# Moving part of the late expert weights' reload from the start of the expert phase into attention

## What was changed

Three parts of the late weights are loaded during attention by GpSimd's queue, once its splits are over: 17 pieces when the values of units 0 to 7 have been used (`v_head` is free), 16 when the scores of unit 13 are done (`stack1`), 16 when those of unit 14 are (`stack2`). Each piece is 256 floats on 128 partitions, 131 kB. The remaining 39 of 88 pieces (5.1 MB) are loaded in one transfer at the start of the expert phase. For this `v_head`, `stack1` and `stack2` are allocated first behind the first half of `w_all`, and GpSimd waits for the three loads before its part of attention ends. The count that the first late tile waits for stays 80 (row numbers and four loads).

```diff
--- before.py
+++ after.py
@@ -83,6 +83,9 @@
 NEAR_Q = 32 + 2 * REACH
 NEAR_W = P + 2 * REACH
 STACK = 2 * 2 * T
+
+LATE_ENDS = [n // PIECE for n in (VHEAD * VROW + HD, VHEAD * VROW + HD + STACK, VHEAD * VROW + HD + 2 * STACK)]
+LATE_PIECES = E // 2 * 2 * GK // PIECE
 CONSTS = ["anti", "tri", "iota8", "steps", "tile_after", "token_rows"]
 
 
@@ -716,7 +719,7 @@
     link(eng.tensor_scalar(past[:, :, 0], past[:, :, 0], float(E - 1), None, ALU.min))
     link(eng.tensor_copy(mem["tile_expert"][:], past[:, :, 0]))
     link(eng.tensor_scalar(past[:, :, 0], past[:, :, 0], float(1 - E // 2), 0.0, ALU.add, ALU.max))
-    link(eng.tensor_scalar(past[:, :, 0], past[:, :, 0], 1.0, 16.0 * (E // 2), ALU.min, ALU.mult))
+    link(eng.tensor_scalar(past[:, :, 0], past[:, :, 0], 1.0, 16.0 * 4, ALU.min, ALU.mult))
     link(eng.tensor_scalar(past[:, :, 0], past[:, :, 0], 16.0, None, ALU.add))
     link(eng.tensor_copy(mem["tile_loads"][:], past[:, :, 0]))
 
@@ -858,7 +861,14 @@
                     pool.dma_start(mem["w_split"][slot].rearrange("c p f -> p c f"), mem["w_all"][:, at:at + 2 * GK].bitcast(FP32)
                                    .rearrange("p (c f) -> p c f", f=PIECE)).then_inc(sem["w_stored"], 16)
                     pool.wait_ge(sem["w_stored"], 16 * (slot + 1))
-            pool.wait_ge(sem["w_late"], 16)
+
+            pool.wait_ge(sem["values_added"], NU // 2 * STEPS)
+            load_late(mem, sem, pool, 0, LATE_ENDS[0])
+            pool.wait_ge(sem["scores_ready"], 2 * STEPS * (NU - 2))
+            load_late(mem, sem, pool, LATE_ENDS[0], LATE_ENDS[1])
+            pool.wait_ge(sem["scores_ready"], 2 * STEPS * (NU - 1))
+            load_late(mem, sem, pool, LATE_ENDS[1], LATE_ENDS[2])
+            pool.wait_ge(sem["w_late"], 16 * 4)
             pool.wait_ge(sem["sums_set"], 16 + 16 * B)
 
         def maxT_slot(u):
@@ -1118,6 +1128,12 @@
 
 
 
+def load_late(mem, sem, queue, first, end):
+
+    late = mem["w_all"][:, E // 2 * 2 * GK:].bitcast(FP32).rearrange("p (n f) -> p n f", f=PIECE)
+    queue.dma_start(late[:, first:end], mem["w_split"].rearrange("s c p f -> p (s c) f")[:, first:end]).then_inc(sem["w_late"], 16)
+
+
 def phase_experts(nc, io, mem, sem, out):
 
 
@@ -1176,10 +1192,7 @@
         @block.gpsimd
         def _(pool):
 
-            for e in range(E // 2, E):
-                pool.dma_start(w_all[:, e * 2 * GK:(e + 1) * 2 * GK].bitcast(FP32).rearrange("p (c f) -> p c f", f=PIECE),
-                              mem["w_split"][e - E // 2].rearrange("c p f -> p c f"))\
-                    .then_inc(sem["w_late"], 16)
+            load_late(mem, sem, pool, LATE_ENDS[2], LATE_PIECES)
             for t in range(NTILE):
                 pool.wait_ge(sem["y_ready"], t + 1)
                 if t:
@@ -1563,10 +1576,11 @@
             mem["ones"] = carve([P // 2], FP32).bitcast(BF16)
             mem["tile_after"] = mem["w_gu"][0:1, E * GK - NTILE:]
             mem["steps"] = mem["w_gu"][:, E * GK - NTILE - NT:E * GK - NTILE]
-            keep([("bias_qk", [P, BQ], FP32), ("bias_q0", [P, HALF], FP32), ("near", [96, 4, 2 * NEAR_W - REACH], BF16), ("anti", [96, 32], BF16),
+
+            keep([("v_head", [P, VHEAD * VROW + HD], FP32), ("stack1", [P, STACK], FP32R), ("stack2", [P, STACK], FP32R),
+                  ("bias_qk", [P, BQ], FP32), ("bias_q0", [P, HALF], FP32), ("near", [96, 4, 2 * NEAR_W - REACH], BF16), ("anti", [96, 32], BF16),
                   ("tri", [P, P], BF16), ("iota8", [P, E], FP32), ("rise_pick", [P, 3], FP32),
-                  ("v_head", [P, VHEAD * VROW + HD], FP32), ("v_tail", [P, (NT - VHEAD) * VROW + HD], FP32),
-                  ("stack0", [P, STACK], FP32R), ("stack1", [P, STACK], FP32R), ("stack2", [P, STACK], FP32R)])
+                  ("v_tail", [P, (NT - VHEAD) * VROW + HD], FP32), ("stack0", [P, STACK], FP32R)])
             mem["stacks"] = [mem[f"stack{b}"][:].rearrange("p (w h t) -> p w h t", w=2, h=2) for b in range(NBUF)]
             keep([("rowmax", [P, 2, 2, 2, QT, 2], FP32), ("negmax", [P, HU * QT], FP32), ("maxT", [HU * QT, 2, P], FP32R)])
             phase_project(nc, io, mem, sem)
```

## The computation

```python
def attn(x, Wq, bq, Wk, bk, Wv, bv, Wo, bo, et_gate, is_gate, time_bias):
    # Q, K, V = x @ W.T + b, split in 16 heads of 16
    scores = einsum('bhqd,bhkd->bhqk', Q, K) / sqrt(16)
    idx = clip(arange(T)[None] - arange(T)[:, None] + 62, 0, 124)
    scores = scores + sigmoid(et_gate) * time_bias[idx] + is_gate
    return (softmax(scores) @ V) @ Wo.T + bo

def ffn(x, w_router, w_gate, w_up, w_down):
    probs = softmax(xf @ w_router.T)
    topw, topi = top_k(probs, 2)
    topw = topw / sum(topw)
    hidden = silu(xf @ w_gate[e].T) * (xf @ w_up[e].T)     # every expert e
    return sum_e combine[:, e] * (hidden @ w_down[e].T)

xn = layernorm(x)
x = x + attn(xn, ...) + ffn(xn, ...)
```

## Baseline

| what | value |
|---|---|
| median of 3 runs | 1469.39 us (1467.82 to 1473.15) |
| profiled execution: its time, its span | 1467.52 us, 1465.5 us |
| TensorE busy | 1379.4 us (94%) |
| granted TensorE clock, mean | 0.976 of full |
| last scores of attention, first rows' transpose of the experts, first gate and up product | 896.28, 905.70, 907.50 us |
| end of GpSimd's last weight split | 815.08 us |
| issue of the four late loads (L1180) | 906.12 us, 5.44 us of issue |
| TensorE waits for rows `xs`, 905 to 950 us | 9.2 us in 2 waits |
| TensorE waits for the rows of maxima, `stack<-maxT`, 300 to 900 us | 11.3 us in 8 waits, the longest 3.4 us |

### Its profile

The page is one execution under the profiler, slowest core; times in us unless marked ns, Lnnn a source line. Parts: engine busy times, 40 slices in busy tenths (PEclk is TensorE's granted clock), DMA queues, the critical chain, the costliest instruction groups (busy, mean ns, idle before and its releaser), DMA issues. The chain is left out here.

```text
span 1465.5 us, 34047 instructions
## 1 busy us (share of the span) xinstructions
PE 1379.4 (94%) x12852; PEld 921.7 (63%) x12852; DVE 1078.1 (74%) x2539; ACT 911.8 (62%) x1329; POOL 455.8 (31%) x388
## 2 busy tenths in 40 slices
PE   5899999999999999999899997799999999999987
PEld 4655344444434444444344434799999999999986
DVE  6687899999889989999899920366566566566544
ACT  5542676777667767777677785355555555555544
POOL 4500202115777753243345201122222222222212
PEclk9998899999999999999999998899999999999999
DMA  6873333364533446568646003965565565565678
GB/s 206 242 180 125 47 51 47 104 162 110 96 75 87 100 86 154 164 164 230 176 146 154 6 10 89 349 156 148 155 158 149 155 158 150 157 157 148 154 185 258
DMA packets 205631, 207.02 MB, mean 141 GB/s; under 512 B 86190, under 2 KB 176768, under 8 KB 204322
## 3 DMA queue, kind: packets, MB, share of 16 engines
q1 hardware_dynamic: 177106, 131.57, 37.1%
q0 software_dynamic: 28368, 73.29, 16.7%
HBM read 136.01 MB, written 68.79 MB: 140 GB/s over the span
## 5 line engine op out<-in xcount | busy, mean ns | idle before, releaser
L1019 ACT ACTIVATE probs<-sc 128x1024 f32<-128x1024 f32 x512 | 522.9, 1025 | 210.2 <-PE sc L939 155.1
L576 DVE CUSTOM_DVE_ANT_0 biased<-sm,bias_qk 128x512 bf16<-128x512 f32 x536 | 348.2, 688 | 35.4 <-PE sm L565 29.0
L1211 PE MATMUL gu<-w_all,x_hi 128*128 x1136 | 291.9, 329 | 1.8 <-DVE x_lo L1314 1.1
L923 PE MATMUL sc<-stack 64*128 64x512 f32 x1024 | 259.2, 503 | 12.4 <-DMA stack<-maxT 11.3
L923 PEld LDWEIGHTS sc<-stack 64*128 64x128 f32 x1024 | 96.2, 185 | 221.3 <-issue 186.3
L1187 POOL DMA_INDIRECT sum_dram<-ys,row_of x71 | 110.6, 1557 | 399.0 <-ACT ys L1287 379.0
L573 DVE TENSOR_REDUCE rowmax<-sm 128x1 f32<-128x512 f32 x354 | 227.8, 685 | 5.9 <-PE sm L565 0.9
L565 PE MATMUL sm<-stack 62*128 62x512 f32 x948 | 207.5, 433 | 8.2 <-DVE rowmax L573 7.4
L1211 PEld LDWEIGHTS gu<-w_all,x_hi 128*128 128x128 f32 x1136 | 201.8, 190 | 2.4 <-issue 2.4
L1327 DVE TENSOR_TENSOR h_lo<-ht,h_hi 128x384 fp32r<-128x384 f32 x142 | 72.5, 552 | 157.3 <-ACT h_hi L1280 157.3
L1211 PE MATMUL gu<-w_all,x_lo 128*128 x568 | 184.0, 324 | 0.0
(11 more groups left out here) (187 smaller groups left out, 1984.5 us busy)
## 6 DMA issues: line engine op xcount, KB each, us to landing
wd_raw<-w_dn_in SPq DMA_DIRECT2D x142, 384.0 KB, 3.7
stack<-qk_dram SPq DMA_DIRECT2D x192, 128.0 KB
qk_dram<-w_gu SPq DMA_DIRECT2D x32, 512.0 KB, 4.5
w_raw<-w_gu_in POOLq DMA_DIRECT2D x8, 1408.0 KB, 7.0
w_split<-w_all POOLq DMA_DIRECT2D x4, 2816.0 KB, 11.1
w_all<-w_split POOLq DMA_DIRECT2D x4, 2816.0 KB, 24.1
xs_dram<-w_gu POOLq DMA_DIRECT2D x18, 512.0 KB, 3.3
xs<-xs_dram SPq DMA_DIRECT2D x71, 128.0 KB, 3.1
```

The source lines that it names most:

```text
L576: return nc.vector.tensor_tensor_reduce(biased, bank, table, 1.0, LOWEST, ALU.add, ALU.max, to)
L923: last = nc.tensor.matmul(sc[:, 2 * hp + s, :], stacks[buf][rows, 1, hp, P * i:P * i + P], stacks[buf][rows, 0, hp, HALF * half:HALF * hal ...
L1019: nc.scalar.activation(probs[:, step % 2, 2 * hp:2 * hp + 2, :], sc[:, 2 * hp:2 * hp + 2, :], ACT.Exp, scale=1.0 / SCALE_INV).then_inc(sem ...
L1211: last = nc.tensor.matmul(gu[:, 2 * j + which, 0:IC], x[:, k, :], w_all[:, bass.ds(e * (2 * GK) + at, IC)], start=(i == 0), stop=(i == 3 * ...
```

## Expected

TensorE was taken to set the end from the first expert tile on, losing time where rows come late. Savings of 6.8 + 3 - 0.5, about 9.3 us, gave 1460.0 us, range 1454.5 to 1465.5.

## On the chip

Faster: a run takes 0.55% less time than it did.

The changed kernel took 1462.39 us (median of 20 runs, 1453.14 to 1475.88), the kernel before 1468.4 us over the 20 runs beside them. The ratio is 0.9945 (95% interval 0.9926 to 0.9964): 8 us less by the ratio, with an interval of 5 to 11 us, and 6 us by the medians. The profiled execution after took 1453.14 us with a span of 1451.1 us, near the lower end of its runs, so the difference of the two profiles, 14.4 us, is larger than the typical one, and the first thing to do is to split it.

A forecast was written before the change was run, and what follows sets the result against it.

The forecast's parts named there:

- The second stall with its slow clock: TensorE's 4.60 us wait for rows at 939.27, early in the expert phase: should vanish whole, saving 6.8 us.
- The first stall gets shorter by 3 us: TensorE's 4.64 us wait at 925.55: rows should land near 922, not 925.5, with the clock recovering sooner, saving 3 us.
- The early loads cost about 0.5 us in attention: Three loads during attention could delay rows of maxima at the last change of unit, by up to 1 us; summed as 0.5.
- The strongest way to the other side: Early loads delay the last attention units by several microseconds; both tiles' rows queue behind the single large transfer, keeping both stalls: 1473 us.

## Afterwards

### Why the prediction was right, and in which step it was not

The main cause: before, the rows of the third and the fourth expert tile came while the 11.5 MB reload of the late weights ran, and TensorE waited 4.64 and 4.60 us for them; with 5.1 MB left at that place the second wait is gone. From the first rows' transpose to the hidden transposes of the fourth tile TensorE took 44.87 us before and 38.34 us after, 6.53 us less, in a kernel that became 0.55% faster (8 us by the ratio, 6 by the medians; 0.36 to 0.74%, so that it became faster is shown, and that it did so by over 0.5% is not). With the early loads kept and the whole late half loaded again at the old place the stretch took 45.14 us and the kernel 0.9990 of the time before: moving the traffic away is what gains, and not anything that happens in attention.

- **The second stall with its slow clock is worth 6.8 us and vanishes whole: right.** After the change the tile that had taken 13.69 us takes 6.86. The price of a stall is more than its 4.6 us of idle time: in the 6.85 us after the rows came the granted clock was 0.67 before (939.27 to 946.12) and 0.64 after the one stall that is left, and 1.00 in the next 6.87 us. At full clock the work between two rows' transposes takes 6.87 us, all of it busy. The prediction had read the slow clock from 920 to 925 us, at 0.83; TensorE was idle for 4.1 of those 5 us, and the slow work came behind them, at 0.66 (925.55 to 932.40).
- **The first stall gets shorter by 3 us: wrong.** It was 4.60 us after for 4.64 before, and the rows came 19.97 us after the first rows' transpose, for 19.85. The step took the rows to land when all traffic asked for, 5.1 MB of late weights and 1.2 MB of rows and down weights, had moved at 400 GB/s, 16 us after 907. The bytes were right: 19.97 us at the measured 319 GB/s are 6.4 MB. The rate was too high, as in the first five microseconds the transfers were only getting under way (127 GB/s from 898.4 to 903.4 after, 99 GB/s from 905 to 910 before). And the rows do not wait for the end of the load: in the kernel before they came as soon, with 6.0 of the 11.5 MB of its load still to move. They wait for the 0.8 MB of down weights ahead of them on their own queue, which gets 64 to 74 GB/s beside a late load (1.08 and 1.26 MB in 17 us), so how much of the load is left behind the rows made no difference to them. What makes the difference is whether it ends in time. When TensorE was ready for the rows, 15.4 us after the first rows' transpose, the 5.1 MB load was still running, and when they came it had just about ended (5.01 of its 5.11 MB had moved). With 3.0 MB of it the stall was 0.43 us, and without any it was gone and the stretch took 31.15 us.
- **Why the rows' queue gets so little:** over 17 us after the change the late load's queue and the rows' queue sent 1232 and 1293 packets, but of 4 kB and of 1 kB. The Trainium skill, page "DMA: Bandwidth & Descriptors", section "Queues, rings and completion order", says that each DMA engine takes turns between its queues by whole packets, typically of 9 to 17 descriptors. If the packets that the profile counts are those, equal numbers are to be expected while both queues have work, and the trace agrees within 5% here (before the change 1372 and 1098, within 25%). No run changed a packet's size, so this stays an argument.
- **The early loads cost about 0.5 us in attention, by late rows of maxima: not so, they cost nothing.** Attention's last two units, beside which they ran, took 80.06 us after the change and 80.08 before, and TensorE did not wait for rows of maxima there; it was 97% busy at a clock of 1.00. With the early loads and the old reload together the kernel took 0.9990 (0.9963 to 1.0016) of the time before, the same as with only the new places of attention's operands (0.9989).
- **The strongest way to the other side, both stalls kept behind the single large transfer, 1473 us:** half of it came true, as the first stall stayed; the second did not.
- **The sum:** 6.8 + 3 - 0.5 = 9.3 us became 6.8 + 0 - 0. The forecast of 1460.0 lies 2.4 us below the measured 1462.39, about the size of the missing 3 us. That the time fell into the range says little for the steps: the range is 11 us wide and would have held it with either step about the first stall.

In the two profiles attention also ended 7.0 us earlier after the change (892.93 for 899.94), which would seem half of the gain. It is neither the placement of the operands nor the early loads. With the new places alone the kernel took 0.9989 (0.9961 to 1.0017) of the time before, and all of the 7.0 us but 0.02 had arisen before 812.87 us, while the first early load was issued at 828.16. In the profiles of five kernels with these places, which do the same until GpSimd's last split, attention ended at 892.93, 898.45, 899.86, 904.77 and 906.81 us. What differs between them is at least in part how long TensorE waits for the rows of maxima at the changes of unit (7.8, 9.3, 12.0, 14.2 and 15.3 us in all, in the same order); why those waits vary was not tried.

### What to carry to other kernels

A bulk load that nobody waits for can still cost time on the critical path, through the small transfers that it delays and what stands ahead of them on their queue; look for the waits of other tensors inside its window, and price each wait with the slow clock behind it. When such a load is cut, what counts is whether the rest ends before the next small transfer is due, counted from when the traffic has really started and with the small queue's own share; here a rest of 5.1 MB freed one of two tiles, and one of 3.0 MB nearly both. And one pair of profiles can differ elsewhere, for reasons that are not the change, by as much as the change gains: split the difference by stretches, see whether it arises before the change can act, and run the suspicious half alone.

### What the runs showed of the hardware

- In 17 us in which two queues had work, they sent packets in about equal number (1293 and 1232), so the one with 1 kB packets moved 1.26 MB while the one with 4 kB packets moved 4.99 MB. Two transfers of 384 KB on the first took 9.5 and 14.1 us to land for 3.4 and 3.8 without the other queue's load, and 128 KB behind them took 11.0 us instead of the median 3.1.
- A stall of 4.6 us left TensorE's granted clock at 0.64 to 0.67 on average over the following 6.85 us: part of that time at 1.2 instead of 2.4 GHz. The idle time and the slower tile behind it cost 6.8 us together.
- Loads of weights into SBUF beside attention, at 390 GB/s with the DMA engines full from 835 to 840 us, left TensorE at a clock of 1.00, and the stretch of attention around them took 80.06 us, for 80.08 without them.
